# A macaron block on one core: x loaded in quarters, projection residues made earlier, the tails of two FFN stages reordered

## The chip, the core and the metric

The kernel runs on one core of one Trainium2 chip. Its time is the device time of one execution in microseconds (us), the median of several runs. The profile is one further execution, taken by the hardware profiler; its engines are PE (TensorE), DVE (VectorE), ACT (ScalarE), POOL (GpSimd) and SP (SyncE, which issues all DMAs). L12 is line 12 of the kernel before.

## What is computed

x has 2048 tokens of 128 features. Three residual steps follow one another: half a feed-forward network whose operands are rounded to FP4 in blocks of 16, an attention with 16 heads of 64, and the same half network again.

```python
x = y
x = x + 0.5 * ffn(layernorm(x), w_gate, w_up, w_down)
x = x + attn(layernorm(x), Wq, bq, Wk, bk, Wv, bv, Wo, bo)
x = x + 0.5 * ffn(layernorm(x), w_gate, w_up, w_down)

def fp4_linear(x, w):                       # q: each block of 16 scaled by max|.|/6, rounded to the FP4 grid
    return einsum('bsk,nk->bsn', q(x), q(w))
def ffn(x):                                 # 128 -> 352 -> 128
    return fp4_linear(silu(fp4_linear(x, w_gate)) * fp4_linear(x, w_up), w_down)
```

## The kernel before

Each engine has its own list of instructions, in an order written out by hand; semaphores join them, and an engine that waits holds up everything behind the wait in its list. The 2048 tokens are 16 tiles of 128 (x[:, t, :]).

**Start.** SP issues x as one DMA (L273), then the FFN weights, the three projection weights wq, wk and wv into wf, the biases bq and bk, and wo, bo and bv. DVE waits for all of x, makes the statistics of 16 tiles (L921, L799), their variance (L805) and, with a square root on ACT (square_root, L574), the inverse deviation (norm_root, L813 to L820). DVE then quantizes the FFN weights: block scales and codes (L929), rounded with the help of an Abs on ACT (L637; DVE L935 and on), until w_quant. PE transposes the quantized weights (L1115, L1120); ACT copies the gate/up part as gu_hi (L642), DVE takes what is left as gu_lo (L941). ACT casts wf to f16 as w_hi (L635) in between. DVE and POOL each apply the norm to half of x; codes_x makes the FP4 codes of some tiles, abs_x on ACT and round_x on DVE round them, and POOL scales them in pairs of tiles (scale_x, L429 to L436). ACT casts a pair's high half (cast_x, L597), POOL makes the low half (low_x, L442), PE transposes it (turn_x, L1139), ACT copies that (copy_x, L582).

**First FFN.** Eight groups of two tiles, group(s) g = 0 to 7: PE gate_up(g) (L1157), ACT silu(g) (L587), DVE gate(g) (L860), DVE codes_h(g) (L837, L871), ACT abs_h(g) (L601), DVE round_h(g) (L877, L882), POOL scale_h(g) (L450, L454; for the last group DVE's scale_last, L899), PE turn_h(g, 0 and 1) (L1171), ACT copy_h (L605), PE down(g) (L1182), DVE residual(g) (L888). The function groups(k) on ACT and on DVE and ffn(k) on PE interleave them, gate_up two groups ahead. For k = 0 ACT loads the Sqrt table in pass i = 5 (L620), and PE makes residue(0) after down(6).

**Transition to the projections.** residue(c) (L1124, two banks of 512 columns) gives what the f16 weights lost: wf minus w_hi / 256, by one f32 matmul (two records at L1128) and one f16 matmul (L1129) for each bank; ACT evicts it as w_lo (low_w, L611). After down(7) PE runs residue(1), transposes the second norm's x (turn_xn, L1213), runs residue(2), the output bias product (L1227), and differences of neighbouring quarters of x (turn_xd, L1236, L1238). ACT and DVE split each result into a high and a low f16 half (L664, L674 and L968, L972). Then eight rounds of q and k projections follow (project, L1249 to L1251), which ACT (L683 and on), DVE (L984 and on) and POOL (L484, L494) turn into halves that SP stores to DRAM; ACT's stage buffers are free again when an earlier store has landed.

**Attention.** PE scores (L1339), ACT Exp (L721), DVE and POOL splits, PE weighting (L1360, L1364); every eight steps ACT copies an output unit (copy_o, L731), 64 in all. After the last one ACT loads the Sqrt table (L757) and copies turned outputs for the output projection (L768).

**Second FFN.** DVE joins the projected quarters to x, normalizes and codes them (loop over b), and goes on with gate(8), codes_h(8), round_x(7) and groups(1). ACT runs copy_x(8), the last square root, the Silu table (L772), silu(8), copy_x(9), abs_x(7), two casts, silu(9), abs_h(8), copy_x(10) and groups(1).

## Time and profile before

| | before |
|---|---|
| runs (us) | 1238.14, 1238.81, 1241.41 |
| median (us) | 1238.81 |
| the profiled execution: its time, its span (us) | 1243.19, 1241.4 |
| busy share of the span: PE, DVE, ACT, POOL | 91%, 89%, 81%, 64% |
| granted PE clock, mean | 0.968 |

The span goes from the first to the last instruction. A row of a timeline reads: start in us, duration in us, engine, line, operation, output<-input with their shapes, and count; in square brackets the idle time of the engine just before it and what ended that. Instructions that overlap in the engine's pipeline can start a little before the one ahead has ended. A granted clock of 1.00 is 2.4 GHz, 0.50 is 1.2 GHz.

### The profile page before, as it was taken

What the parts mean: (1) busy time and instruction counts of PE and PEld (TensorE: products, weight loads), DVE (VectorE), ACT (ScalarE), POOL (GpSimd) and SP (SyncE); (2) the same over time, 40 slices, a digit from 0 to 9 for tenths busy, and PEclk for the clock granted to TensorE, in tenths of its full rate; (3) what the DMA queues carried; (4) which work ended last, traced back from release to release, by engine and by line L of the source; (5) the groups of instructions that cost most, each with busy time, mean ns of one, the idle gap of its engine ahead of it and who ended that gap; (6) DMA issues with size and microseconds to landing.
All of it is one profiled execution on the core that took longest, in us unless ns stands there. A gap on an engine that the chain in (4) does not pass through costs nothing.

```text
span 1241.4 us, 35485 instructions
## 1 busy us (share of the span) xinstructions
PE 1129.1 (91%) x14019; PEld 704.4 (57%) x14019; DVE 1107.8 (89%) x2074; ACT 1008.7 (81%) x1319; POOL 792.9 (64%) x911
## 2 busy tenths in 40 slices
PE   1579787699999999999999999999999999998766
PEld 0356332166666666666666666666666666667645
DVE  6787667599999999999999999999999999874787
ACT  3344666599999999999999999999999999776733
POOL 4651772057776777667776777677767776893541
PEclk9888999699999999999999999999999999999978
DMA  4000977624050505314050523325051422000000
GB/s 122 1 1 23 347 290 227 173 38 105 9 113 3 112 5 110 82 33 99 15 113 2 113 54 60 75 40 112 2 112 28 87 50 40 3 2 2 2 9 26
DMA packets 68709, 88.11 MB, mean 71 GB/s; under 512 B 42112, under 2 KB 51264, under 8 KB 68544
## 3 DMA queue, kind: packets, MB, share of 16 engines
q1 hardware_dynamic: 68544, 85.84, 28.2%
q8 instruction: 112, 1.84, 0.7%
q14 instruction: 53, 0.43, 0.1%
HBM read 58.36 MB, written 27.33 MB: 69 GB/s over the span
## 4 chain that ended last, share of the span: by engine, by line
PE 78%; DVE 9%; ACT 4%; POOL 4%; DMA 2%; issue 2%; SPq 1%; ACTq 0%; POOLq 0%; DVEq 0%
PE ps L1339 27%; PE ps L1360 20%; PE ps L1290 11%; PE ps L1364 9%; PE ps L1182 3%; POOL arena L517 2%; PE ps L1157 1%; DMA q_lo<-arena 1%; DVE arena L1041 1%; DVE arena L837 1%; PE ps L1426 1%; PE ps L1312 1%; ACT arena L605 1%; DVE arena L871 1%; DVE arena L1002 1%
## 5 line engine op out<-in xcount | busy, mean ns | idle before, releaser
L721 ACT ACTIVATE arena<-ps,shift 128x1024 f32<-128x1024 f32 x512 | 568.9, 1115 | 42.2 <-PE ps L1339 35.2
L1026 DVE TENSOR_TENSOR arena<-arena 128x768 f16<-128x768 f32 (+1 forms) x512 | 583.1, 1141 | 13.3 <-ACT arena L721 13.3
L517 POOL TENSOR_TENSOR arena<-arena 128x256 f16<-128x256 f32 (+1 forms) x512 | 337.5, 660 | 285.9 <-ACT arena L721 285.9
L1360 PEld LDWEIGHTS ps<-arena 128*128 128x128 bf16 x4096 | 358.9, 97 | 113.6 <-issue 78.8
L1339 PE MATMUL ps<-arena 64*128 64x512 f16 x3328 | 404.8, 378 | 0.4 <-DMA arena<-mrow 0.4
L1360 PE MATMUL ps<-arena 128*128 128x129 f16 x4096 | 397.6, 222 | 4.1 <-POOL arena L517 3.3
L1364 PE MATMUL ps<-arena 128*128 128x65 f16 x4096 | 387.7, 193 | 0.3 <-issue 0.3
L1002 DVE CUSTOM_DVE_ANT_0 arena<-ps,arena 128x512 f32<-128x512 f32 x512 | 349.6, 683 | 34.0 <-PE ps L1298 27.1
L1364 PEld LDWEIGHTS ps<-arena 128*128 128x128 f16 x4096 | 362.7, 98 | 0.5 <-issue 0.5
L702 ACT ACTIVATE arena<-ps 128x512 f32<-128x512 f32 x512 | 304.2, 594 | 40.9 <-PE ps L1290 26.8
L1339 PEld LDWEIGHTS ps<-arena 64*128 64x128 f16 x3328 | 161.5, 95 | 168.4 <-issue 3.8
L1290 PE MATMUL ps<-arena 64*128 64x512 f16 x512 | 198.1, 387 | 9.2 <-ACT arena L702 6.9
L1298 PE MATMUL ps<-arena 64*128 64x512 f16 x512 | 197.9, 387 | 1.4 <-DVE mx L1002 1.4
L531 POOL TENSOR_TENSOR arena<-arena 128x256 f32<-128x256 f32 x64 | 92.4, 1444 | 1.0 <-ACT arena L731 1.0
L1290 PEld LDWEIGHTS ps<-arena 64*128 64x128 f16 x512 | 47.9, 94 | 74.8 <-ACT arena L702 19.3
L542 POOL TENSOR_TENSOR arena<-arena 128x256 f16<-128x256 f32 x64 | 87.7, 1371 | 0.1
L535 POOL TENSOR_TENSOR arena<-arena 128x256 f32<-128x256 f32 x64 | 84.7, 1324 | 0.1
L539 POOL CAST arena<-arena 128x256 f16<-128x256 f32 x64 | 67.6, 1056 | 0.1
L484 POOL TENSOR_TENSOR arena<-arena 128x1024 f16<-128x1024 f32 x16 | 33.8, 2129 | 44.9 <-DVE arena L984 44.9
L1298 PEld LDWEIGHTS ps<-arena 64*128 64x128 f16 x512 | 47.9, 94 | 3.9 <-DVE mx L1002 2.5
L587 ACT ACTIVATE arena<-ps 128x704 f32<-128x704 f32 x16 | 12.1, 756 | 42.2 <-PE ps L1157 42.2
L1157 PE MATMUL ps<-gu_hi,arena 128*128 128x352 f16 x128 | 33.0, 368 | 11.4 <-DVE arena L860 7.6
(139 smaller groups left out, 1036.4 us busy)
## 6 DMA issues: line engine op xcount, KB each, us to landing
arena<-q_hi SPq DMA_DIRECT2D x64, 256.0 KB, 5.2
v_all<-arena SPq DMA_DIRECT2D x16, 516.0 KB, 2.7
arena<-v_all SPq DMA_DIRECT2D x16, 516.0 KB, 10.1
arena<-dk_hi SPq DMA_DIRECT2D x32, 256.0 KB, 4.1
arena<-q_lo SPq DMA_DIRECT2D x32, 256.0 KB, 6.1
arena<-dk_lo SPq DMA_DIRECT2D x32, 256.0 KB, 6.7
q_hi<-arena SPq DMA_DIRECT2D x8, 512.0 KB, 4.2
dk_hi<-arena SPq DMA_DIRECT2D x8, 512.0 KB, 3.7
```

The lines of the kernel that those rows point to most:

```text
L517: nc.gpsimd.tensor_tensor(pl[:, r, 0:n], pf[:, r, 0:n], pf[:, r, 0:n].bitcast(BF16)[:, 1::2], ALU.subtract).then_inc(split_p, 1)
L531: nc.gpsimd.tensor_tensor(o3, o4[:, :, 0:DK], o4[:, :, DK:2 * DK], ALU.add).then_inc(o_summed, 1)
L542: nc.gpsimd.tensor_tensor(o_lo[here], n3, o_hi[here], ALU.subtract).then_inc(olo_done, 1)
L702: nc.scalar.activation(rl[g % 2], ps[:, 6, :], ACT.Relu).then_inc(relu_done, 1)
L721: nc.scalar.activation(pf[:, s % RING, :].rearrange("p (b c) -> p b c", b=2), ps[:, 2 * (s % 2):2 * (s % 2) + 2, :], ACT.Exp, scale=DK ** ...
L1002: nc.vector.tensor_tensor_reduce(out=junk, in0=ps[:, 7, :], in1=rl[g % 2], scale=1.0, scalar=LOW, op0=ALU.add, op1=ALU.max, accum_out=mx[: ...
L1026: nc.vector.tensor_tensor(pl[:, r, n:2 * QW], pf[:, r, n:2 * QW], pf[:, r, n:2 * QW].bitcast(BF16)[:, 1::2], ALU.subtract).then_inc(split_ ...
L1290: nc.tensor.matmul(ps[:, 6, :], mq[0:DK, h % 2, n // 2 * P:(n // 2 + 1) * P], mk[0:DK, h % 2, n % 2 * QW:(n % 2 + 1) * QW], start=True, st ...
L1298: nc.tensor.matmul(ps[:, 7, :], mq[DK:P, h % 2, n // 2 * P:(n // 2 + 1) * P], mk[DK:P, h % 2, n % 2 * QW:(n % 2 + 1) * QW], start=True, st ...
L1339: last = nc.tensor.matmul(ps[:, 2 * (s % 2) + i, :], keys[rows, a, kt] if keys is not None else one[rows, :], moving[i][rows, a, q], start ...
L1360: nc.tensor.matmul(o, pf[:, r, cols].bitcast(BF16)[:, 1::2], vt, start=(k == 0 and i == 0 and q % 2 == 0), stop=False, skip_group_check=True)
L1364: last = nc.tensor.matmul(o[:, DK:VW], pl[:, r, cols], vt[:, DK:VW], start=False, stop=(k == STEPS - 1 and i == 1), skip_group_check=True)
```

## The change

- x is loaded by four DMAs, each with its own semaphore; DVE makes the statistics of a quarter when it lands. ACT loads the Sqrt table while x loads.
- ACT's cast of wf waits only for wq, wk and wv; the wait for bq and bk gets a semaphore of its own, in front of the first q activation on ACT and the first q work on DVE.
- residue(0) and residue(1) go to the head of PE's list, before the transposes of the FFN weights, into banks 6, 7 and 0, 1; ACT evicts them after its Silu table load. The first turn_x waits for both evictions. residue(2) goes behind down(7).
- POOL's low_x(0, 1) goes ahead of scale_x(0, 2).
- In the first FFN's tail the Sqrt table is loaded in pass i = 7 instead of i = 5.
- In the transition DVE applies the norm to the first eight tiles only after the second variance; PE's output bias product goes to bank 3 and ahead of the transposes; the difference transposes are interleaved with the others, and the last quarter's (turn_xn(3), turn_xd(3)) go behind three of the four first q projections; ACT's and DVE's splits follow that order.
- The Sqrt table after attention is loaded ahead of the last copy_o.
- In the second FFN gate(8) and codes_h(8) go ahead of the last quarter's codes_x; its abs_x goes behind abs_h(8), its round_x behind codes_h(9).

```diff
@@ -256,7 +257,8 @@
-        XD_BANK = (None, 4, 6, 7)
+        XD_BANK = (None, 4, 5, 7)
+        W_BANK = (6, 0, 6)
@@ -270,7 +272,8 @@
         def _(sp):
-            sp.dma_start(x[:, :, :], x_rows).then_inc(x_in, 16)
+            for c in range(UNITS):
+                sp.dma_start(x[:, 4 * c:4 * c + 4, :], x_rows[:, 4 * c:4 * c + 4, :]).then_inc(x_in[c], 16)
@@ -279,8 +282,8 @@
                 sp.dma_start(wf[:, i * E:(i + 1) * E], w).then_inc(p_in, 16)
-            sp.dma_start(bqk[:, 0:PAIRS], bq).then_inc(p_in, 16)
-            sp.dma_start(bqk[:, PAIRS:2 * PAIRS], bk).then_inc(p_in, 16)
+            sp.dma_start(bqk[:, 0:PAIRS], bq).then_inc(b_in, 16)
+            sp.dma_start(bqk[:, PAIRS:2 * PAIRS], bk).then_inc(b_in, 16)
@@ -461,8 +464,8 @@
             scale_x(0, 1)
+            low_x(0, 1)
             scale_x(0, 2)
-            low_x(0, 1)
@@ -607,7 +610,7 @@
                 act.wait_ge(w_resid, c + 1)
-                b = (1, 3, 6)[c]
+                b = W_BANK[c]
@@ -616,7 +619,7 @@
                         silu(g0 + i + 2)
-                    if k == 0 and i + 3 == PAIRS:
+                    if k == 0 and i + 1 == PAIRS:
@@ -630,13 +633,16 @@
             act.wait_ge(ident_ready, 2)
+            load_table(5, ACT.Sqrt)
             square_root(0, 0, T)
-            act.wait_ge(p_in, 16 * 5)
+            act.wait_ge(p_in, 16 * 3)
...
             load_table(0, ACT.Silu)
+            low_w(0)
+            low_w(1)
@@ -656,23 +662,26 @@
             square_root(1, 0, T - 2)
-            low_w(0)
-            low_w(1)
+            low_w(2)
...
+            def split_xd(c):
+                act.wait_ge(xdt_done, c)
+                nc.scalar.activation(xd_hi[:, (c - 1) * QW:c * QW], ps[:, XD_BANK[c], :], ACT.Copy
+                                     ).then_inc(xdhi_done, 1)
...
             split_xt(1)
-            low_w(2)
+            split_xd(1)
             split_xt(2)
+            split_xd(2)
             split_xt(3)
-            for c in range(1, 4):
-                act.wait_ge(xdt_done, c)
-                nc.scalar.activation(xd_hi[:, (c - 1) * QW:c * QW], ps[:, XD_BANK[c], :], ACT.Copy
-                                     ).then_inc(xdhi_done, 1)
+            split_xd(3)
+            act.wait_ge(b_in, 16 * 2)
@@ -752,9 +761,10 @@
                     if (j + 1) % STEPS == STEPS - 1:
+                        if last and j + 2 == PS:
+                            load_table(2, ACT.Sqrt)
...
-            load_table(2, ACT.Sqrt)
@@ -772,11 +782,11 @@
             copy_x(PAIRS + 1)
-            abs_x(7, T - 4, T)
...
             abs_h(PAIRS)
+            abs_x(7, T - 4, T)
@@ -908,6 +918,8 @@
                     codes_h(g0 + i + 1)
+                    if k and i == 0:
+                        round_x(7, T - 4, T)
@@ -917,8 +929,9 @@
-            dve.wait_ge(x_in, 16)
-            norm_stats(range(T))
+            for c in range(UNITS):
+                dve.wait_ge(x_in[c], 16)
+                norm_stats(range(4 * c, 4 * c + 4))
@@ -952,27 +965,38 @@
             norm_root(1, 0, T - 2)
-            norm_apply(0, T // 2, xn_b, xn_ready)
...
             norm_var(T - 2, T)
+            norm_apply(0, T // 2, xn_b, xn_ready)
+            norm_root(2, T - 2, T)
             norm_apply(T // 2, T - 2, xn_b, xn_ready)
-            norm_root(2, T - 2, T)
             norm_apply(T - 2, T, xn_b, xn_ready)
+            dve.wait_ge(bias_done, 1)
+            nc.vector.tensor_tensor(bo_all[:, :], bo_row[:, :], ps[:, 3, 0:D], ALU.add).then_inc(bias_added, 1)
...
                                  ).then_inc(ones_set, 1)
-            for c in range(4):
+
+            def low_xt(c):
...
                                         xt_hi[:, c * QW:(c + 1) * QW], ALU.subtract).then_inc(xlo_done, 1)
-            for c in range(1, 4):
+
+            def low_xd(c):
...
                                         xd_hi[:, (c - 1) * QW:c * QW], ALU.subtract).then_inc(xdlo_done, 1)
-            dve.wait_ge(bias_done, 1)
-            nc.vector.tensor_tensor(bo_all[:, :], bo_row[:, :], ps[:, 5, 0:D], ALU.add).then_inc(bias_added, 1)
+
+            low_xt(0)
+            low_xt(1)
+            low_xd(1)
+            low_xt(2)
+            low_xd(2)
+            low_xt(3)
+            low_xd(3)
+            dve.wait_ge(b_in, 16 * 2)
@@ -1094,12 +1118,12 @@
                 norm_apply(4 * b, 4 * b + 4, xn)
+                if b == UNITS - 1:
+                    gate(PAIRS)
+                    codes_h(PAIRS)
...
                     round_x(4 + b, 4 * b, 4 * b + 4)
-            gate(PAIRS)
-            codes_h(PAIRS)
-            round_x(7, T - 4, T)
@@ -1107,7 +1131,19 @@
+            def residue(c):
+
+                for n in range(2):
+                    b, cols = W_BANK[c] + n, slice((2 * c + n) * QW, (2 * c + n + 1) * QW)
+                    nc.tensor.matmul(ps[:, b, :], ident[:, :], wf[:, cols], start=True, stop=False)
+                    last = nc.tensor.matmul(ps[:, b, :], minus16[:, :], w_hi[:, cols], start=False, stop=True)
+                last.then_inc(w_resid, 1)
...
             pe.wait_ge(ident_ready, 5)
+            pe.wait_ge(p_in, 16 * 3)
+            pe.wait_ge(whi_done, 1)
+            residue(0)
+            residue(1)
@@ -1121,19 +1157,13 @@
-            def residue(c):
-
-                for n in range(2):
-                    b, cols = (1, 3, 6)[c] + n, slice((2 * c + n) * QW, (2 * c + n + 1) * QW)
-                    nc.tensor.matmul(ps[:, b, :], ident[:, :], wf[:, cols], start=True, stop=False)
-                    last = nc.tensor.matmul(ps[:, b, :], minus16[:, :], w_hi[:, cols], start=False, stop=True)
-                last.then_inc(w_resid, 1)
...
                     pe.wait_ge(xt_ready, g)
+                else:
+                    pe.wait_ge(wsplit, 2)
@@ -1199,11 +1229,6 @@
                     down(g0 + i)
-                    if k == 0 and i == PAIRS - 2:
-                        pe.wait_ge(p_in, 16 * 5)
-                        pe.wait_ge(whi_done, 1)
-                        pe.wait_ge(mul_done, PAIRS)
-                        residue(0)
@@ -1214,21 +1239,16 @@
-            residue(1)
-            turn_xn(0)
-            pe.wait_ge(wsplit, 1)
-            turn_xn(1)
+            pe.wait_ge(h_neg, PAIRS)
             residue(2)
-            turn_xn(2)
...
             pe.wait_ge(bv_spread, 1)
-            pe.wait_ge(res_done, PAIRS)
+            pe.wait_ge(mul_done, PAIRS)
             for c in range(PAIRS):
-                last = nc.tensor.matmul(ps[:, 5, 0:D], bv_wide[:, c, :], wo_sb[:, c, :], start=(c == 0),
+                last = nc.tensor.matmul(ps[:, 3, 0:D], bv_wide[:, c, :], wo_sb[:, c, :], start=(c == 0),
...
             last.then_inc(bias_done, 1)
-            pe.wait_ge(wsplit, 2)
-            turn_xn(3)
@@ -1239,10 +1259,13 @@
+            turn_xn(0)
+            turn_xn(1)
             turn_xd(1)
-            pe.wait_ge(wsplit, 3)
+            turn_xn(2)
+            pe.wait_ge(res_done, PAIRS)
             turn_xd(2)
-            turn_xd(3)
+            pe.wait_ge(bias_added, 1)
@@ -1257,6 +1280,10 @@
                     if c == 0:
+                        if b == 3:
+                            turn_xn(3)
+                            pe.wait_ge(wsplit, 3)
+                            turn_xd(3)
```

## Rows read from the trace of the kernel before

**Rows 1.** Page, part 4: the chain that ended last, by engine.

```profile
PE 78%; DVE 9%; ACT 4%; POOL 4%; DMA 2%; issue 2%; SPq 1%; ACTq 0%; POOLq 0%; DVEq 0%
```

**Rows 2.** Instructions of L731 (copy_o): durations min/median/max in ns, first and last start.

```profile
L731 ACT ACTIVATE arena<-ps x64: 600/601/602, 262.1 to 1127.2; 128x516 f32<-128x516 f32 x64
```

**Rows 3.** Timeline of DVE, the start.

```profile
7.54 3.19 DVE L799 BATCH_NORM_STATS2 stats<-x 128x6 f32<-128x128 f32 x16 [7.54 <-DMA x<-in_y]
...
14.68 0.25 DVE L820 RECIPROCAL ln_s<-ln_s 128x16 f32<-128x16 f32 x1
...
21.35 1.33 DVE L935 SCALAR_TENSOR_TENSOR arena<-arena 128x1120 f32<-128x1120 f32 x1
...
28.72 0.89 DVE L941 SCALAR_TENSOR_TENSOR gu_lo<-ps,gu_hi 128x704 f16<-128x704 f32 x1
...
45.94 0.89 DVE L860 SCALAR_TENSOR_TENSOR arena<-ps,arena 128x704 f32<-128x704 f32 x1 [2.07 <-ACT arena L587]
```

**Rows 4.** Timeline of ACT, the start.

```profile
12.22 1.28 ACT L574 ACT_TABLE_LOAD   x1 [12.22 <-DVE ln_s L807]
...
15.18 2.76 ACT L635 ACTIVATE arena<-arena 128x3072 f16<-128x3072 f32 x1 [1.44 <-DMA arena<-in_bk]
19.15 1.14 ACT L637 ACTIVATE arena<-arena 128x1120 f32<-128x1120 f32 x1 [1.21 <-DVE arena L929]
...
27.51 0.74 ACT L642 ACTIVATE gu_hi<-ps 128x704 f16<-128x704 f32 x1
```

**Rows 5.** Timeline of POOL, the start.

```profile
36.86 1.06 POOL L429 TENSOR_SCALAR arena<-arena 128x256 f32<-128x256 f32 x1 [0.16 <-POOL arena L436]
...
39.39 0.67 POOL L442 TENSOR_TENSOR arena<-arena 128x256 f16<-128x256 f32 x1
```

**Rows 6.** Timeline of ACT, from the first FFN's tail to the projections.

```profile
83.68 1.28 ACT L577 ACT_TABLE_LOAD   x1
...
105.81 1.02 ACT L611 ACTIVATE arena<-ps 128x1024 f16<-128x1024 f32 x1 [2.83 <-PE ps L1129]
...
118.21 2.35 ACT L683 ACTIVATE arena<-ps,arena 128x1024 f16<-128x1024 f32 x2 [0.76 <-PE ps L1251]
...
148.73 2.12 ACT L683 ACTIVATE arena<-ps,arena 128x1024 f16<-128x1024 f32 x2 [5.94 <-DMA q_lo<-arena]
```

**Rows 7.** Timeline of PE, the first FFN's tail.

```profile
96.56 1.91 PE L1128 MATMUL ps<-arena,ident 128*128 128x512 f32 x2
...
102.02 1.60 PE L1182 MATMUL ps<-wd_t,arena 128*128 128x128 f32 x12 [0.64 <-ACT arena L605]
103.46 1.02 PE L1128 MATMUL ps<-arena,ident 128*128 128x512 f32 x2
```

**Rows 8.** Timeline of SP's queue, the start.

```profile
7.76 0.43 SPq L281 DMA_DIRECT2D arena<-in_wv_t  x1
```

**Rows 9.** DMA issues: xcount, KB each, median us from issue to landing.

```profile
arena<-in_wv_t SPq DMA_DIRECT2D x1, 512.0 KB, 5.7
```

**Rows 10.** Stretches: us, PE busy (xcount), granted PE clock, DMA share, GB/s.

```profile
98.00:100.00 2.00, 2.00 (x4) 0.50 0.00 0
```

**Rows 11.** Timelines of DVE and of PE, the second FFN's last group.

```profile
1224.73 0.89 DVE L860 SCALAR_TENSOR_TENSOR arena<-ps,arena 128x704 f32<-128x704 f32 x1
...
1237.11 1.60 PE L1182 MATMUL ps<-wd_t,arena 128*128 128x128 f32 x12 [0.58 <-ACT arena L605]
```

**Rows 12.** Timeline of DVE: gates of groups 2, 3 and 7.

```profile
51.87 0.89 DVE L860 SCALAR_TENSOR_TENSOR arena<-ps,arena 128x704 f32<-128x704 f32 x1
...
60.29 0.89 DVE L860 SCALAR_TENSOR_TENSOR arena<-ps,arena 128x704 f32<-128x704 f32 x1 [1.47 <-ACT arena L587]
...
84.25 0.89 DVE L860 SCALAR_TENSOR_TENSOR arena<-ps,arena 128x704 f32<-128x704 f32 x1
```

**Rows 13.** Timeline of ACT: the last output copy of attention.

```profile
1127.17 0.60 ACT L731 ACTIVATE arena<-ps 128x516 f32<-128x516 f32 x1 [3.66 <-PE ps L1364]
```

**Rows 14.** Timeline of DVE: the second gate of the second FFN.

```profile
1186.41 0.89 DVE L860 SCALAR_TENSOR_TENSOR arena<-ps,arena 128x704 f32<-128x704 f32 x1 [1.16 <-ACT arena L587]
```

More of the change, by code:

```diff
@@ L92, in macaron_kernel @@
         wd_t = sb("wd_t", [P, FC, D], F32)
-        warm = sb("warm", [P, 4], F32)
+        warm = sb("warm", [P, 8], F32)
         stats = sb("stats", [P, T, 6], F32)
```

4 lines of the change are left out of this document (2 added, 2 removed).

## The prediction

> **What bounds the kernel now.** I read the page first: the chain that ended last runs through PE for 78% of the span [rows 1]. The long attention stage makes that share: its 64 output copies start from 262.1 to 1127.2, 13.73 us apart in the mean, at 0.60 us each [rows 2]. The change leaves that loop alone, except for one table load after its last Exp, so its share says nothing about this edit. What counts are four short stages around it: the start up to the first FFN's second group, that FFN's tail with the transition to the projections, the end of attention, and the start of the second FFN. For each I took the timeline engine by engine and asked which wait ends last.
>
> At the start that is DVE: it waits for x until 7.54, then computes 3.19 us of statistics, waits for a table load on ACT, and runs almost unbroken from 14.68 to 28.72 [rows 3, 4]. Then POOL's order holds: the low half of x's second pair (39.39) stands behind the scaling of the third pair (36.86) [rows 5], and DVE's gate of group 1 waits 2.07 us for what follows from it [rows 3]. In the tail, a table load (83.68) delays ACT's copies [rows 6], and residue 0 occupies PE from 96.56 while the last group's transposes stand behind it [rows 7].
>
> **The start.** Three quarters' statistics run while x still loads. If the last quarter lands when the whole did, 0.8 of the 3.19 us remain: 2.4 saved (0 if all quarters land together, 3.2 if the last comes early). The square-root table's 1.28 us [rows 4] move under the load, where ACT has nothing else. So the norm's root, at 14.68, comes 3.7 earlier, at 11.0, and DVE's weight codes and POOL's half of the norm with it.
>
> Not all of that arrives. ACT's cast of the projection weights (15.18, 2.76 us) stands ahead of the weights' Abs (19.15, 1.14 us) [rows 4]. It no longer waits for the biases (that wait goes to the first q activation, long after they land) but still for wv, issued at 7.76 [rows 8] and landed 5.7 later [rows 9], at 13.5; three more issues ahead of it, 0.47 us each from start to start, put it at 13.5 to 14.9. I take 14.2, the middle: cast until 17.0, Abs until 18.1. DVE's first rounding of the weights, at 21.35 [rows 3], then starts at 18.1: 3.25 earlier.
>
> Then the new work: residues 0 and 1 now precede the FFN weights' transposes on PE, and their two evictions (1.02 us each, after 105.81 [rows 6]) precede the gate/up weights' copy on ACT. At the low clock (granted 0.50, 1.2 GHz, while residue 0 ran [rows 10]) one residue is twice 1.91 plus a short f16 matmul, some 4.2 us; at the high level (2.4 GHz) it is half of that, 2.15 [rows 7]. From 17.0 the two end between 21.3 and 25.5. PE has been idle until then, so the first is at the low level as at 96.56; after such a stretch of work the clock had risen by 102.02 [rows 7], so I take 24.2, nearer to the low end. One more eviction (1.0), a cast (0.4, an estimate from the copy's 0.74) and the copy (0.74 [rows 4]) let DVE start the low weights at 26.4 instead of 28.72: 2.35 earlier (3.25 if DVE alone limits it, 1.0 if everything is at the low clock). What DVE gained is thus partly turned into a wait behind PE and ACT; the cover is gone from the moment the transposes are late, and every us more on PE costs one.
>
> POOL's swap brings the second low half from 39.39 to about 37.2; the 2.07 us for which DVE's gate waited [rows 3] go with it, no more, since DVE's own rounding is next. The scaling that is moved back is wanted only by group 2. Start: 2.35 + 2.07, **4.5 saved** (2.5 to 5.5).
>
> One rule of the Trainium skill speaks against the quarters: "DMA: Bandwidth & Descriptors", section Bandwidth, advises batching transfers to 1 MiB or more, and its Anatomy section gives a fixed 2.0 us for each. By that, as an estimate, quarters paid one behind the other would land 6 us later. Here wv, the third of three 512 KB loads issued 0.47 us apart, landed 5.7 us after its issue [rows 9], so their fixed parts overlap; the sum goes by that row.
>
> **Tail and transition.** Residues 0 and 1 leave PE here, and the table load goes behind the last copies of group 6, where ACT waits for group 7's transposes. The second FFN's last group shows this order already, with neither: its gate at 1224.73, its down product done at 1237.11 + 1.60, 14.0 us later [rows 11]. Group 7's gate at 84.25 [rows 12] plus 14.0 gives 98.2, against 102.02 + 1.60 = 103.6 [rows 7]. DVE's extra statistics fall into its waits there. From 103.6 to ACT's first q activation at 118.21 [rows 6] it is 14.6 us, and PE is busy throughout. Residue 1 goes (2.15), three projection groups (1.9, nine f16 matmuls at some 0.21) now come ahead of the last difference transposes: 98.2 + 14.6 - 2.2 + 1.9 = 112.5. DVE's norm steps are now late next: its two root chains, sixteen applies and the output bias' addition still stand ahead of what PE wants, for which I add 0.8 as an estimate (0 to 2). The q activation starts at 113.3: **4.9 saved** (3.0 if residue 2 falls to the low clock, 6.5 if the down products rise from it). In the new order ACT's first q activation and DVE's work behind it stand after the last difference's split, so the early q products gain nothing by themselves.
>
> **End of attention.** ACT is idle for 3.66 us before the last output copy (1127.17) [rows 13]; a table load of 1.28 with its 0.2 fits there, instead of behind that copy where the first copies of the output projection stood behind it. **1.4 saved** (1.0 to 2.9: less idle time on PE may also spare it a low clock).
>
> **Second FFN's start.** Gate and codes of its first group go ahead of x's last codes (2.0 us of DVE). So the next gate/up product starts 2.0 earlier, and the second gate, at 1186.41 after a wait of 1.16 us for its silu [rows 14], loses that wait and the 0.7 us rounding of x that stands ahead of it: 1184.6. The postponed rounding goes behind group 1's codes; POOL's scaling of the seventh pair waits for it, no earlier than before, but is wanted only groups later. **1.8 saved** (0.5 to 2.0).
>
> **Sum.** 4.5 + 4.9 + 1.4 + 1.8 = 12.6. The profiled execution's 1243.19 us (span 1241.4) becomes 1230.6; it stands 4.4 above the median of the runs, 1238.81, which becomes **1226.2**.
>
> **Rivals.**
> - The clock falls otherwise. From 51.87 to 60.29 one group took 8.4 us, while the four up to 84.25 took 6.0 each [rows 12]; one low stretch thus costs 2.5. One more, with the residues all low (1.3) and a low transition (1.9), gives 1231.9; one fewer, with the transition high, gives 1219 to 1222. For it: four stages get other gaps. Against: no row tells where. 0.12 each way.
> - The gains of the first half are swallowed by the stores. ACT waits 5.94 us for q's store at 148.73 [rows 6]; if those stores ended at their old time, only 1.4 + 1.8 stay: 1235.6. Against: the first store follows the first q activation, and the wait is between stores. 0.06.
> - The change does not do what it says at the start: the quarters land one behind the other, as by the rule named above. With x 6 us later and 2.4 + 1.28 saved, the root comes 2.3 later than now; POOL's swap gives 2.1 back: start 0, total 8.1, 1230.7. Against: the overlap in [rows 9]. 0.03.
> - Slower: attention's steps settle at another length, since its engines enter it in other phases. 63 steps; from 0.20 us more a step the saving is gone, at 0.26 it is 1242.6. Against: all engines move together, and 13.73 us holds from the first copy to the last [rows 2]. 0.04.
>
> **How the numbers follow.** The forecast's own case, 1222 to 1231, has 0.63. The range for 8 in 10, with the bounds of the residues, the DVE waits and the clock either way, is 1219 to 1233. About 0.3% (3.7 us) is what a measurement can tell: faster than 1235.1 in the forecast, both clock cases and the serial quarters, 0.90; within it, the swallowed gain, 0.06; slower 0.04.
>
> **What would show it.** DVE's root near 11.0 and its first rounding of the weights near 18.1; residue 1 ended before 25.5 with the transposes right behind; gate 1 near 41.4; the Sqrt load before ACT's copies of group 7 with no one waiting; the first q activation 9.4 earlier, near 108.8; the output copies still 13.73 apart; the second FFN's second gate 12.6 earlier. It is wrong if wv lands after 15, if PE's transposes stand idle behind a residue beyond 26, or if DVE waits in the transition for PE's late transposes.

## The result and the profile after

The changed kernel takes **1226.93 us** in the median (1225.24 to 1229.81, four runs), against 1238.54 for the kernel before on the same chip: ratio 0.9899, 95% interval 0.9884 to 0.9915. The prediction was 1226.2, between 1219 and 1233, faster. Run twice more beside the experiments, the changed kernel took 1227.92 and 1225.67; all its twelve runs have a median of 1226.8, the 25 runs of the kernel before beside them one of 1239.8. The profiled execution after takes 1229.81 us (span 1228.0): 13.4 less in the span than the one before, where the sum said 12.6. The kernel before was profiled once, in an execution as long as the longest of its 25 runs (1243.19 us; they go from 1235.58 to 1243.54), and the profiled execution after is the longest of the twelve; so the 13.4 compares two long executions, and every stretch of before rests on one.

The table cuts the profiled executions at places that every version has. The first two columns and the last are times from the span's start; the others are lengths of a stretch, so a shift further ahead does not enter. "Root" is the last reciprocal of the first norm on DVE, "gate 1" the gate of the first FFN's second group, "gate 7" that of its last group, "q" the first q activation on ACT, "copy" the last output copy, "join" the first statistics of the second FFN's norm (the expectations call it the second norm), "gate (2)" the second gate of the second FFN, "end" the end of the last residual on DVE.

| version | root | gate 1 | root to gate 7 | gate 7 to q | q to copy | copy to join | join to gate (2) | gate (2) to end | end |
|---|---|---|---|---|---|---|---|---|---|
| before | 14.68 | 45.94 | 69.57 | 33.96 | 1008.96 | 15.15 | 44.09 | 52.76 | 1239.17 |
| after | 10.41 | 42.14 | 68.77 | 29.16 | 1009.35 | 12.19 | 42.10 | 53.79 | 1225.77 |
| after, second profile | 10.18 | 41.26 | 68.13 | 29.17 | 1009.30 | 12.19 | 42.11 | 52.04 | 1223.12 |
| after, third profile | 10.72 | 41.27 | 67.53 | 28.25 | 1009.15 | 12.19 | 42.11 | 51.49 | 1221.44 |
| x whole | 13.19 | 43.02 | 66.81 | 28.28 | 1010.03 | 12.20 | 41.91 | 54.07 | 1226.49 |
| POOL's old order | 10.64 | 42.88 | 70.15 | 28.75 | 1007.34 | 12.20 | 42.11 | 51.35 | 1222.54 |
| residues in the tail | 10.41 | 41.30 | 67.87 | 32.73 | 1008.79 | 12.19 | 42.11 | 51.46 | 1225.56 |
| tail's table early | 9.88 | 41.45 | 68.54 | 32.81 | 1009.29 | 12.18 | 42.12 | 51.46 | 1226.28 |
| table behind last copy | 10.27 | 41.31 | 68.01 | 28.26 | 1009.39 | 15.19 | 42.10 | 54.00 | 1227.22 |
| old second FFN | 10.70 | 41.03 | 67.30 | 28.38 | 1009.16 | 12.19 | 44.12 | 52.70 | 1224.55 |
| transposes first | 10.72 | 41.78 | 68.67 | 27.15 | 1007.60 | 12.19 | 42.10 | 51.52 | 1219.95 |
| residue in the gap | 10.06 | 40.80 | 67.71 | 28.27 | 1009.08 | 12.20 | 42.11 | 54.01 | 1223.44 |
| transposes and root first | 10.17 | 41.43 | 68.30 | 27.45 | 1009.06 | 12.19 | 41.92 | 53.79 | 1222.88 |
| all three | 10.79 | 41.13 | 67.32 | 28.37 | 1008.44 | 12.19 | 42.08 | 52.00 | 1221.19 |

Two columns are steady to about 0.2 us in every version that leaves their stretch alone: copy to join and join to gate (2). The others are not: from root to gate 7, gate 7 to q and gate (2) to the end the changed kernel's own three executions differ by 1.2, 0.9 and 2.3 us, and from q to the copy all versions by 2.7. Verdicts on a single term therefore go by its stretch, those on the total by the runs.

**The start.** DVE's timeline after (start, duration, engine, line, operation; in brackets the idle time and what ended it):

```profile
3.81 1.71 DVE L809 BATCH_NORM_STATS2 stats<-x 128x6 f32<-128x128 f32 x8 [3.81 <-DMA x<-in_y]
6.05 1.75 DVE L809 BATCH_NORM_STATS2 stats<-x 128x6 f32<-128x128 f32 x8 [0.53 <-DMA x<-in_y]
...
10.41 0.25 DVE L830 RECIPROCAL ln_s<-ln_s 128x16 f32<-128x16 f32 x1
...
17.92 1.33 DVE L948 SCALAR_TENSOR_TENSOR arena<-arena 128x1120 f32<-128x1120 f32 x1 [0.74 <-ACT arena L641]
...
26.40 0.89 DVE L954 SCALAR_TENSOR_TENSOR gu_lo<-ps,gu_hi 128x704 f16<-128x704 f32 x1 [1.63 <-ACT gu_hi L648]
...
40.53 1.69 DVE L863 SCALAR_TENSOR_TENSOR arena<-arena 128x1024 f32<-128x1024 f32 x1 [1.38 <-ACT arena L594]
42.14 0.88 DVE L870 SCALAR_TENSOR_TENSOR arena<-ps,arena 128x704 f32<-128x704 f32 x1
```

Against [rows 3]: all statistics are done at 7.80, only 0.26 after x as a whole used to land; the root comes 4.27 earlier, the weights' first rounding 3.43, the low half of the gate/up weights 2.32 (26.40, as predicted to the tenth), and gate 1 3.80. The wait of 2.07 at gate 1 is gone, but a new one of 1.38 stands ahead of x's rounding. ACT and PE in the same stretch:

```profile
14.10 2.76 ACT L639 ACTIVATE arena<-arena 128x3072 f16<-128x3072 f32 x1 [4.63 <-DMA arena<-in_wv_t]
...
24.32 1.02 ACT L614 ACTIVATE arena<-ps 128x1024 f16<-128x1024 f32 x1 [1.66 <-PE ps L1139]
...
25.55 0.75 ACT L648 ACTIVATE gu_hi<-ps 128x704 f16<-128x704 f32 x1
```

```profile
17.00 2.04 PE L1138 MATMUL ps<-arena,ident 128*128 128x512 f32 x2 [17.00 <-ACT arena L639]
...
21.40 1.59 PE L1138 MATMUL ps<-arena,ident 128*128 128x512 f32 x2
...
23.05 1.02 PE L1138 MATMUL ps<-arena,ident 128*128 128x512 f32 x2
...
24.12 0.77 PE L1151 MATMUL ps<-ident,arena 128*128 128x128 f32 x6
```

PE starts the residues at half speed (two records of 512 columns in 2.04 us), gets faster in the third bank and has its full speed in the fourth (1.02). The residues end at 24.1, the weights' transposes stand right behind, their copy on ACT at 25.55 behind the second eviction, and DVE waits 1.63 for it: the chain that the prediction drew. And SP's queue, with the landing of what it issues (KB each, median us from issue to landing):

```profile
0.72 2.08 SPq L276 DMA_DIRECT2D x<-in_y  x4
...
7.20 0.43 SPq L284 DMA_DIRECT2D arena<-in_wv_t  x1
```

```profile
x<-in_y SPq DMA_DIRECT2D x4, 256.0 KB, 3.9
...
arena<-in_wv_t SPq DMA_DIRECT2D x1, 512.0 KB, 6.9
```

Three issues more did not move wv's issue back: it stands at 7.20, earlier than in [rows 8], since in the kernel before the issue behind x's one DMA took 2.23 us (1.71 to 3.94) and here none ahead of wv's takes more than about 0.5. But wv lands 6.9 later instead of 5.7 [rows 9], so the cast starts at 14.10, the middle of the predicted 13.5 to 14.9 by another way.

**Tail and transition.** ACT, PE and DVE after, around the table load, the last three down products and q:

```profile
87.14 1.28 ACT L580 ACT_TABLE_LOAD   x1
...
90.78 0.92 ACT L608 ACTIVATE arena<-ps 128x384 f32<-128x384 f32 x2 [2.14 <-PE ps L1201]
...
108.34 2.11 ACT L692 ACTIVATE arena<-ps,arena 128x1024 f16<-128x1024 f32 x2
```

```profile
80.33 2.73 PE L1212 MATMUL ps<-wd_t,arena 128*128 128x128 f32 x12 [0.70 <-ACT arena L608]
...
87.18 2.93 PE L1212 MATMUL ps<-wd_t,arena 128*128 128x128 f32 x12 [1.09 <-ACT arena L608]
...
91.75 1.60 PE L1212 MATMUL ps<-wd_t,arena 128*128 128x128 f32 x12 [0.58 <-ACT arena L608]
93.19 1.02 PE L1138 MATMUL ps<-arena,ident 128*128 128x512 f32 x2
```

```profile
106.69 0.69 DVE L984 TENSOR_TENSOR arena<-ps,arena 128x512 f16<-128x512 f32 x1 [1.38 <-ACT arena L669]
...
109.55 2.48 DVE L1008 TENSOR_SCALAR arena<-ps,arena 128x1024 f32<-128x1024 f32 x2 [0.38 <-ACT arena L692]
```

After the table load ACT still waits 2.14 for the transposes: nobody waits for the load, unlike [rows 6]. From gate 7 to the last down product's end it is 14.2 us (91.75 + 1.60 less 79.18; predicted 14.0), from there to q 15.0 (predicted 15.1). The waits of DVE for which the prediction added 0.8 are there: 0.51 for the last root (at 98.77), 1.38 in the split. Tail and transition save 4.80 together, predicted 4.9.

**End of attention and second FFN.** ACT, then DVE:

```profile
1114.05 1.28 ACT L580 ACT_TABLE_LOAD   x1
...
1117.69 0.60 ACT L740 ACTIVATE arena<-ps 128x516 f32<-128x516 f32 x1 [2.15 <-PE ps L1390]
1118.19 1.94 ACT L778 ACTIVATE arena<-ps 128x1024 f16<-128x1024 f32 x2
1120.58 2.13 ACT L778 ACTIVATE arena<-ps 128x1024 f16<-128x1024 f32 x2 [0.46 <-PE ps L1433]
```

```profile
1171.98 0.89 DVE L870 SCALAR_TENSOR_TENSOR arena<-ps,arena 128x704 f32<-128x704 f32 x1
```

The load lies in the idle time of [rows 13], of which 2.15 of the 3.66 are left; the copies for the output projection follow the last output copy at once. The second gate has no wait left and stands 14.4 earlier than in [rows 14]. The loop between is what it was: the 64 output copies run from 252.6 to 1117.69, 13.73 apart, as in [rows 2].

### The profile page after: what moved, and what is told of

Its sections match the earlier page's. It is cut to its first block, busy times and chain, and to the rows that moved or that the text cites. A ratio compares the mean times of both kernels' runs of the same rounds, so it can differ in the third digit from the quotient of the medians.

```text
span 1228.0 us, 35487 instructions
## 1 busy us (share of the span) xinstructions
PE 1127.3 (92%) x14019; PEld 702.3 (57%) x14019; DVE 1107.8 (90%) x2074; ACT 1009.3 (82%) x1320; POOL 790.2 (64%) x911
## 4 chain that ended last, share of the span: by engine, by line
PE 77%; DVE 7%; ACT 5%; POOL 5%; DMA 3%; issue 2%; SPq 1%; POOLq 0%; DVEq 0%; ACTq 0%
PE ps L1365 28%; PE ps L1386 20%; PE ps L1316 11%; PE ps L1390 9%; PE ps L1212 3%; POOL arena L520 2%; DMA q_lo<-arena 1%; PE ps L1187 1%; DVE arena L1065 1%; PE ps L1338 1%; ACT arena L608 1%; DVE arena L1026 1%; PE ps L1452 1%; DVE arena L881 1%; ACT ps L604 1%
## 5 line engine op out<-in xcount | busy, mean ns | idle before, releaser
L432 POOL TENSOR_SCALAR arena<-arena 128x256 f32<-128x256 f32 x16 | 20.5, 1279 | 36.0 <-DVE arena L863 19.0
```

## The experiments

All experiments start from the changed kernel. In the stages outside the loop PE's level differs from execution to execution, so each is read in its own stretch first, then in the total. The changed kernel was run again beside the first three and beside the last three; the four between (from the tail's table to the transposes first) have only the kernel before beside them and are compared by their ratios to it. Three parts of the change were not undone singly: the early Sqrt load, the cast's shorter wait, and the new order of norm and differences in the transition.

**The changed kernel again** (no edit).

> The changed kernel unaltered, as the measure for the runs beside it. Both theories: 1226 to 1229 us, some 11 to 12.5 below the kernel before. The theory of the waits (each stage gives what its last wait gave up) expects the same stage times as in the profile of after: first rounding of the weights near 17.9, gate 1 near 42.1, first q activation near 108.3. The rival, that a good part of the gain is where the low stretches of the PE clock happened to fall, expects these places to differ by 2 us or more between two executions of the same kernel.

1227.92 us (1227.16 to 1228.94), ratio 0.9899. The three places that were named come 0.9 earlier (17.00, 41.26 and 107.48): more than the theory allows, less than the rival's 2 us. ACT's cast begins at 13.18, since wv landed 0.9 sooner; from gate 7 to gate (2) the stretches repeat. The stretch from gate (2) to the end is 1.75 shorter: the last down product there takes 1.60 instead of 2.93.

**x in one DMA.**

```diff
-            for c in range(UNITS):
-                sp.dma_start(x[:, 4 * c:4 * c + 4, :], ...).then_inc(x_in[c], 16)
+            sp.dma_start(x[:, :, :], x_rows).then_inc(x_in[0], 16)
...
-            for c in range(UNITS):
-                dve.wait_ge(x_in[c], 16)
-                norm_stats(range(4 * c, 4 * c + 4))
+            dve.wait_ge(x_in[0], 16)
+            norm_stats(range(T))
```

> After, but x in one DMA again, one wait, one group of statistics. The theory of the waits: the norm's root comes some 2.9 later (10.4 to 13.3), but most of that is swallowed, because in after the weights' rounding waits 0.74 for ACT's cast behind wv, and DVE's low weights wait 1.63 for the residues on PE: DVE would reach the low weights at about 27.2 instead of 26.4. Cost 0.8 us (0.3 to 1.3). The rival, that DVE's statistics bind the start by themselves, expects the full 2.9 at gate 1 and in the total.

1228.81 us (1228.59 to 1230.57), 0.9 above the changed kernel beside it: the theory's 0.8, not the rival's 2.9. DVE's start in this version:

```profile
7.40 3.19 DVE L808 BATCH_NORM_STATS2 stats<-x 128x6 f32<-128x128 f32 x16 [7.40 <-DMA x<-in_y]
...
13.19 0.25 DVE L829 RECIPROCAL ln_s<-ln_s 128x16 f32<-128x16 f32 x1
...
27.27 0.89 DVE L952 SCALAR_TENSOR_TENSOR gu_lo<-ps,gu_hi 128x704 f16<-128x704 f32 x1
```

The quarters are worth 3.0 us at the root (13.19 against 10.18) and 1.75 at the low half (27.27 against 25.52), where DVE now has no wait: 1.26 of the gain goes into the wait behind PE and ACT. Against the first profile, where wv landed later, only 0.87 is left at the low half (27.27 against 26.40). The cast begins at 13.88, within what the changed kernel itself shows (13.18 to 14.37 in its three profiles), so the extra issues cost wv nothing. This version keeps the early Sqrt load: from DVE's start to the root it takes 5.79, against 7.14 in [rows 3], so that load is worth 1.35 there.

**POOL's old order.**

```diff
-            low_x(0, 1)
             scale_x(0, 2)
+            low_x(0, 1)
```

> After, but POOL scales the third pair of x ahead of the second pair's low half again. The theory of the waits: turn_x(1) moves from 35.7 back by one scaling, 2.6 us, and gate 1 from 42.1 to about 44.0, since DVE's own rounding ends at 42.1 now: cost 1.9 us (1.5 to 2.6). The rival, that the order on POOL does not matter because DVE's codes are what gate 1 waits for, expects 0 to 0.3.

1227.05 us (1225.96 to 1230.91): no cost in the total, a miss. In its stretch the theory holds: gate 1 comes 1.6 later (42.88 against 41.26) with a wait of 1.75 for its silu, gate 7 2.5 later, q 2.06 later. Then q to copy takes 1007.34 instead of 1009.30, and the last output copy stands where it stood. The difference lies in the value stage (the value projections between those of q and k and attention's loop), behind its first eviction on ACT: up to that eviction this version takes 0.4 longer, from it to the last copy 2.4 less. Rows of ACT around the wait for a q store, of this version and of the changed kernel beside it:

```profile
140.23 2.12 ACT L692 ACTIVATE arena<-ps,arena 128x1024 f16<-128x1024 f32 x2 [6.04 <-DMA q_lo<-arena]
```

```profile
138.17 2.12 ACT L692 ACTIVATE arena<-ps,arena 128x1024 f16<-128x1024 f32 x2 [6.05 <-DMA q_lo<-arena]
```

The wait for the store moves with q (6.04 and 6.05), so the stores swallow nothing here. The first value eviction comes at 167.39 and 164.90. PE's granted clock from 164 to 172 is 1.00 in this version and 0.79 in the run beside it. In the changed kernel's third profile (below) it is 1.00 as well, and from the first value eviction to the first output copy it takes 85.09 there, against 86.68 in the run beside this version and 84.27 here. Of all 14 profiled executions, the five with a low stretch of the clock there take 86.7 to 87.2, the nine without 84.3 to 85.2. So 1.6 of the 2.4 is a low stretch of the clock that comes and goes in the changed kernel itself, and no answer to POOL's order; what sets the other 0.8 stays open.

**Both residues back in the tail.**

```diff
-            residue(0)
-            residue(1)
...
+                    if k == 0 and i == PAIRS - 2:
+                        residue(0)
...
+            residue(1)
             residue(2)
```

> After, but residues 0 and 1 are made where they were, the first after down(6), the second after down(7), in banks 1 to 4; everything else stays. The theory of the waits: at the start DVE no longer waits for the residues (low weights at about 24.8 instead of 26.4, gate 1 about 1.0 to 1.6 earlier); in the tail residue 0 stands 4.2 us at the low clock ahead of group 7's transposes, and residue 1 another 2.15 behind down(7): first q activation some 5.7 later from gate 7 on. Net cost 4.3 us (3 to 6). The rival, that DVE's norm chain binds the transition anyway, expects the residues' 6.3 us on PE to be hidden down to 2 or less, so that with the start's gain the net is 0 to 1.

The evictions on ACT go back with them, behind the first square root of attention's norm. 1229.2 us (1227.74 to 1229.62), 1.3 above the changed kernel beside it: between the two. Gate 1 stays where it was (41.30 against 41.26), but wv landed later here (cast at 13.86, not 13.18). Counted from DVE's first rounding of the weights, the start is shorter without the residues: the low half follows after 7.31 without a wait, not 8.51, and gate 1 after 23.62, not 24.26; so they cost 0.6 there. In the tail they cost more: gate 7 to q takes 32.73, 3.6 more. PE's timeline there:

```profile
88.48 1.44 PE L1138 MATMUL ps<-arena,ident 128*128 128x512 f32 x2
...
92.49 1.60 PE L1206 MATMUL ps<-wd_t,arena 128*128 128x128 f32 x12 [0.63 <-ACT arena L608]
...
98.23 1.95 PE L1249 MATMUL ps<-wo_sb,arena 128*128 128x128 f32 x16
```

Residue 0 takes 2.6 here, as the clock rises in it (1.44, then 1.02 for its two banks), not the 4.2 that two slow banks would. Last down product and bias product come 1.6 and 3.75 later than in the run beside it (90.89, 94.48): residue 0 holds up the first, residue 1 the second as well. At the last copy this version is 3.0 late, at the end 2.4; its runs show 1.3 in the total.

**The tail's table early.**

```diff
-                    if k == 0 and i + 1 == PAIRS:
+                    if k == 0 and i + 3 == PAIRS:
```

> One part undone: in the first FFN's tail the square-root table is loaded where the kernel before loads it, ahead of the copies of group 6's hidden rows, instead of behind them. Nothing else differs from the changed kernel. Theory (the load stood on the path): ACT's copies of group 6 come 1.3 later, PE's down product of group 6 and the last ones with them, and the first q activation about 1.3 later (1.0 to 2.7), near 108.8 to 110 instead of 107.5 to 108.3; the total follows by 1.3 or, as with the undone POOL order, by less, down to nothing, if the value stage takes up the shift. Rival (without the residues in the tail the load is hidden in either place): first q activation within 0.4 of the changed kernel's.

1229.07 us (1227.4 to 1230.33), ratio 0.9911 (0.9886 to 0.9935), against 0.9899, 0.9899 and 0.9887 of the changed kernel: the intervals overlap, so the stretch has to tell. There the price is 3.6, above the range: gate 7 to q takes 32.81 (29.16 and 29.17 in the first two profiles of the changed kernel). ACT, then PE:

```profile
77.85 1.28 ACT L580 ACT_TABLE_LOAD   x1
```

```profile
79.87 0.88 PE L1201 MATMUL ps<-ident,arena 128*128 128x128 f32 x3 [2.38 <-ACT arena L608]
81.33 2.93 PE L1212 MATMUL ps<-wd_t,arena 128*128 128x128 f32 x12 [0.58 <-ACT arena L608]
...
93.17 2.93 PE L1212 MATMUL ps<-wd_t,arena 128*128 128x128 f32 x12 [0.58 <-ACT arena L608]
95.88 1.44 PE L1138 MATMUL ps<-arena,ident 128*128 128x512 f32 x2
```

The load costs its 1.4 on ACT, and 1.75 is PE's clock. PE waits 2.38 for the copies, and from there to the first bank of residue 2 it runs slowly: the last down product, at 1.60 in the changed kernel, takes 2.93, the bank 1.44 instead of 1.02. From 91 to 97 the granted clock is 0.52 here and 1.00 in the first profile of the changed kernel. The remaining 0.5 was not traced.

**The table behind the last output copy.**

```diff
-                        if last and j + 2 == PS:
-                            load_table(2, ACT.Sqrt)
...
+            load_table(2, ACT.Sqrt)
```

> One part undone: the square-root table is loaded behind the last output copy again, so that the first copies of the output projection's transposes stand behind it on ACT. Theory as predicted (only the load itself): the copies for the output projection begin 1.4 later after the last output copy (1.9 instead of 0.5), and the second norm's first statistics stand 13.6 behind that copy instead of 12.2. Rival (the gap on PE is what counts: it puts the output projection's products at the low level): the statistics stand some 15.1 behind the copy, as in the kernel before (1142.32 less 1127.17), so 2.9 later, and PE's matmuls there take about twice as long at first. Total +1.4 against +2.9.

1229.7 us (1227.79 to 1231.29), ratio 0.9912 (0.9883 to 0.994). Copy to join takes 15.19, 3.0 more: the rival's 2.9, not the theory's 1.4. ACT, and the stretches of that time (us, then busy us of PE, PEld, DVE, ACT and POOL, granted PE clock, DMA share, GB/s):

```profile
1115.93 0.60 ACT L740 ACTIVATE arena<-ps 128x516 f32<-128x516 f32 x1 [3.66 <-PE ps L1389]
1116.55 1.28 ACT L580 ACT_TABLE_LOAD   x1
...
1117.95 1.92 ACT L777 ACTIVATE arena<-ps 128x1024 f16<-128x1024 f32 x2
1120.79 1.02 ACT L777 ACTIVATE arena<-ps 128x1024 f16<-128x1024 f32 x1 [0.92 <-PE ps L1432]
1122.93 1.02 ACT L777 ACTIVATE arena<-ps 128x1024 f16<-128x1024 f32 x1 [1.11 <-PE ps L1432]
```

```profile
1115.00:1120.00 5.00, 2.77 (x48) 2.56 (x46) 0.18 (x1) 3.91 (x5) 3.08 (x6) 0.97 0.02 5
1120.00:1124.00 4.00, 4.00 (x40) 3.60 (x37) 0.00 (x0) 2.05 (x2) 0.00 (x0) 0.62 0.00 0
```

Behind the load PE has little to do (2.77 of 5 us), then the clock is granted at 0.62 in the mean over 4 us, most of them at the lower of its two levels (1.2 and 2.4 GHz), and ACT's copies come 2.1 apart. In the changed kernel the granted clock there is 1.00 and two copies come every 2.4.

The Trainium skill ("ScalarE: Activation LUTs", section "What ACT_TABLE_LOAD costs") gives 1.28 us for the load and another 1.38 for a drain with every switch. The load agrees with the row; the drain does not show, for the first copy starts 1.40 after the load's start (1117.95 less 1116.55, the 0.20 of the warming activation among it). The other 1.6 of this term is PE's.

**The old second FFN.**

```diff
+            abs_x(7, T - 4, T)      # ahead of the silu again
...
-                if b == UNITS - 1:
-                    gate(PAIRS)
-                    codes_h(PAIRS)
...
+            gate(PAIRS)
+            codes_h(PAIRS)
+            round_x(7, T - 4, T)
```

> One part undone: in the second FFN the gate and the codes of its first group stand behind x's last codes again, on DVE and ACT in the old order. Theory: the second gate comes 1.8 to 2.0 later behind the second norm's first statistics (44.3 instead of 42.5), and the end as well: total +1.8 to 2.0. Rival (PE's clock takes it back): the longer gap between the first groups only moves the low stretch, so the second gate is 2 later but the eighth within 0.7, total +0 to +0.7.

1228.4 us (1226.25 to 1228.6), ratio 0.9902. Join to gate (2) takes 44.12, 2.0 more, as the theory says, and DVE shows the old wait of 1.16 for the silu; the eighth gate stands 82.38 behind the join, against 80.63, 80.66 and 79.48 in the changed kernel's three profiles, so 1.7 to 2.9 later: the clock does not take it back before then. The total alone could not tell this: it is 1.6 over the median of the twelve.

**The last transposes first.**

```diff
+            turn_xn(3)
+            pe.wait_ge(wsplit, 3)
+            turn_xd(3)
...
-                        if b == 3:
-                            turn_xn(3)
-                            pe.wait_ge(wsplit, 3)
-                            turn_xd(3)
```

> A step further than the change: in the transition the last quarter's transposes for the norm and for the difference go ahead of all projections, as soon as the output bias has been added, instead of behind three groups of them. Theory (the prediction's 1.9: the first q activation stands behind the last difference's split, so products ahead of the transposes only delay it): DVE's low half of the last difference comes 1.6 to 1.9 earlier, and the first q activation as well, near 106 instead of 107.5 to 108.3. Rival: the split of the last difference is bound by DVE's and ACT's own work there, so the activation moves by under 0.5. The total: the theory gives -1.6, or, if the value stage takes up shifts of 2 us as it did with the undone POOL order, between 0 and -1.6.

**1224.05 us** (1222.48 to 1224.46), ratio 0.9869 (0.9846 to 0.9892): its four runs lie below all twelve of the changed kernel, which was not run beside it. From the output bias product on PE to q it takes 11.46, against 13.0 in the changed kernel (95.34 to 108.34): 1.5 less, just short of the theory's 1.6 to 1.9 and far from the rival's 0.5. ACT there:

```profile
106.54 2.33 ACT L692 ACTIVATE arena<-ps,arena 128x1024 f16<-128x1024 f32 x2 [0.78 <-PE ps L1277]
```

Now q waits 0.78 for PE's first product instead of standing behind the last split. The profiled execution also has one of the two shortest stretches from q to the copy (1007.60), so of the 5.8 between the two profiled executions' ends only some 1.5 belong to the edit.

**The changed kernel a third time** (no edit), beside the three that follow.

> The changed kernel as it is, beside the three that follow. Expected: 1226 to 1229 us, the first q activation 28.2 to 29.2 behind the gate of group 7, the last output copy 1009 to 1010 behind that activation, the second norm's first statistics 12.2 behind that copy.

1225.67 us (1225.52 to 1226.49), ratio 0.9887: 0.3 below the range, the three stretches within it. Here PE stays fast longer in the tail: the down product of group 5 takes 1.60 instead of 2.73, and gate 7 to q 28.25 instead of 29.16. At the start it gets fast sooner: the second bank of the residues takes 1.43 (in the first profile 1.91, and the third 1.59), DVE waits 0.41 for the gate/up weights instead of 1.63, and gate 1 follows 23.07 behind the first rounding instead of 24.22. So the longer wait behind the residues cost the first profile about 1.1 at gate 1.

**The second residue in the gap.**

```diff
-            residue(1)                    # head of PE's list
...
+                if k == 0:                # behind gate_up(0)
+                    pe.wait_ge(wsplit, 1)
+                    residue(1)
```

> One part changed: of the two residues that the start holds, the second goes behind the first group's gate/up products, in the gap in which PE waits for the next codes, and its eviction behind ACT's casts of x; the first stays where the change puts it. Theory (the start came out 0.7 short because DVE waits 1.6 for the gate/up weights' copy, which stands behind two residues and two evictions): the low half of the gate/up weights begins 7.3 to 7.5 behind DVE's first rounding of the weights, with no wait, instead of 8.5, and gate 1 follows 23.1 to 23.6 behind that rounding instead of 24.2; total -0.6 to -1.1. Rival (the residues hold PE's clock up for the first products, so what DVE gains the products lose at the low level): the low half as in the theory, but gate 1 24.2 or more behind the rounding; total 0 to +1.

1227.53 us (1225.35 to 1228.23), against 1225.67 beside it: no gain in the total. The start is best compared with the second profile, where the cast began at about the same time (13.18, here 13.23). The low half comes at 24.50 without a wait, 1.0 earlier than there and 7.45 behind the first rounding, as in the theory. Half of that is left at gate 1 (40.80 against 41.26): 23.75 behind the rounding, between theory and rival. PE's first gate/up product starts at half speed, and DVE waits 0.22 for its silu and 0.82 for ACT ahead of x's rounding. Against the third profile, whose gate 1 follows after 23.07 with both residues in place, nothing is gained. The end is 2 later than there by the last stretch alone (54.01 from gate (2) to the end against 51.49).

**The transposes first, and the last root ahead of the first split.**

```diff
-            split_xt(0)
             square_root(2, T - 2, T)
+            split_xt(0)
```

> The last quarter's transposes ahead of the projections, as in the run before, and on ACT the last quarter's square root ahead of the first quarter's split, for which DVE waited 0.5. Theory: a further 0.3 to 0.5 off the first q activation (26.6 to 26.8 behind the gate of group 7 instead of 27.1); total 1223 to 1224, against 1227 to 1228 for the changed kernel. Rival (the split that now stands behind the root delays PE's second projection group and with it ACT's and DVE's later splits): no further gain, total 1224 to 1225.

1223.62 us (1221.89 to 1226.94), ratio 0.9872. DVE's wait of 0.72 for the root is gone, and from the bias product to q it takes 11.28, 0.2 less than without this edit: short of the theory's 0.3 to 0.5. Behind gate 7 q comes after 27.45, no earlier than without it, since here the down product of group 5 takes 2.73 and in the run before 1.60. The total lies in the theory's range but cannot be told from 1224.05.

**All three.**

> All three together: the second residue behind the first group's products, the last transposes ahead of the projections, the last root ahead of the first split. If the parts add, the first q activation comes at 104.9 to 105.7 and the total is 1222 to 1224, 3 to 5 less than the changed kernel; if the residue in the gap gains nothing, it stands with the kernel that has the other two. Rival (PE's clock falls in another place when the start has less work on PE): 1225 to 1227.

1223.96 us (1222.66 to 1225.24), ratio 0.9868; q at 106.48, not 105: in this execution the last down product takes 2.93, and gate 7 to q 28.37, though the bias product to q takes only 10.5. No more than with the transposes first alone. The twelve runs of the three versions that have the transposes first have a median of 1223.9, 2.9 under the changed kernel's twelve; ten of them are below its lowest. Side by side, the last two versions against the changed kernel's third runs, it is 1.9; the stretch from the bias product to q gave these two 1.7 and 2.5.

## Why the prediction was right, step by step

**What bounds the kernel** held: the loop is untouched, 63 steps of 13.73, and the change is worth what its four short stages give. The rival of longer steps and that of the serial quarters fell.

**The start**: 4.5 predicted at gate 1 (its terms, 2.35 and 2.07, make 4.4), 3.8 measured, 4.7 in the second and third profile. Every step of it is in the rows: the root 11.0 (10.41), the first rounding 18.1 (17.92), the low half 26.4 (26.40), gate 1 41.4 (42.14). The step that was mis-sized is POOL's: its 2.07 was taken whole and gave 1.5 in the first two profiles (what gate 1 gained beyond the low half), because a longer wait for ACT (1.38, before 0.50) and a slower rounding (1.69, before 1.23) took the place of part of it; undone, the order costs 1.6 at gate 1. That the residues would delay DVE behind PE was right (a wait of 1.63), and the 0.9 booked for it (3.25 down to 2.35) was of the right size: gate 1 follows the first rounding 0.6 sooner without the residues, and 1.1 sooner in the third profile. By gate 7 the saving is 5.07, since the longest step between two gates, 8.42 from group 2 to 3 before, is 7.06 from group 1 to 2 here: the clock falling otherwise, which was a rival.

**The quarters** gave 3.0 at the root, not the 2.4 booked: the last quarter did not land when the whole did (7.54, and 7.40 undone) but by 6.9, as all statistics end at 7.80 and its own four take some 0.87 of that. The rule of the Trainium skill named in the prediction ("DMA: Bandwidth & Descriptors", sections Bandwidth and Anatomy) would have put x later, not earlier; both sections describe DMAs that GpSimd issues, and x's are issued by SP.

**The transition**: 4.9 predicted, 4.80 measured (5.71 in the third profile), by both halves (14.0 and 15.1 against 14.2 and 15.0). Undone singly, the residues are worth 3.6 there and the table 3.6; less the 1.5 that the last transposes' new place costs that makes 5.7. The 0.9 above the measured is no more than what the clock moves in this stretch of one kernel (28.25 to 29.17), and about half of the table's 3.6 is PE's clock. The remark that early q products gain nothing by themselves was right and was the way to a faster kernel: the 1.9 that was only booked as a cost is 1.5 to be had back.

**The end of attention**: 1.4 predicted, 2.96 measured. The prediction put the spared low clock into its upper bound (2.9) and took the load alone. The experiment settles it: the rival's 2.9 came, since behind the load PE had been busy for only 2.77 of 5 us and its next 4 us ran at 0.62. Rows of the kernel before would have told it: ACT's copies there come 2.1 apart, where later in the stage two come in 2.4, and the granted clock is 0.57 (columns of the stretch as above):

```profile
1131.83 1.02 ACT L768 ACTIVATE arena<-ps 128x1024 f16<-128x1024 f32 x1 [0.72 <-PE ps L1407]
1133.96 1.02 ACT L768 ACTIVATE arena<-ps 128x1024 f16<-128x1024 f32 x1 [1.11 <-PE ps L1407]
```

```profile
1131.00:1135.00 4.00, 4.00 (x39) 3.55 (x37) 0.00 (x0) 2.15 (x3) 0.00 (x0) 0.57 0.00 0
```

**The second FFN's start**: 1.8 predicted, 1.99 measured; undone, 2.0.

**The carry.** The sum took every shift as carried to the end. From q to the last copy 0.4 was lost (1009.35 against 1008.96), and in the second FFN 1.0 (53.79 against 52.76), by a slow last down product. Together: 5.07 + 4.80 - 0.39 + 2.96 + 1.99 - 1.03 = 13.4 against 12.6. One term was short by 1.6, the others within 0.6, and 1.4 was given back where nothing was expected, so that the total came out this close is in part luck. The 1.0 at the end belongs to that one execution: in the other two profiles the stretch takes 0.7 and 1.3 less than before, and the whole saves 16.1 and 17.7 against the one long profile of before. The runs say 11.6 beside the result and 13.0 over all of them. The swallowing by the stores did not happen (the wait behind q moved from 148.73 to 139.03, with q).

## What to carry to other kernels

Put a table load, a cast or a late residue where its engine waits for something else anyway, and price it on the engine that waits for it: here a load of 1.4 us cost 3.0 and 3.6, about half of it because PE ran at the low level after the gap. When several edits feed one wait, undo them singly, and look at their stretch, not only at the total. And where a moved product is only "no gain by itself", look for what stands behind it: turning that order round gave another 1.5 us at once.

## What the runs showed of the hardware

- Four DMAs of 256 KB issued back to back (2.08 us in all) fed DVE from 3.81 on and were all there by 6.9 (by 6.7 and 7.2 in the other two profiles); the one of 1 MB was there by 7.54 and 7.40.
- The landing of one load at the start, wv, varies by 1.2 us between executions of one kernel (cast at 14.10, 13.18 and 14.37). Gate 1 followed it in the second (42.14, then 41.26), not in the third (41.27), where PE got fast one bank sooner.
- PE's level in short stages differs between executions of one kernel: the down product of group 5 took 2.73, 2.73 and 1.60 in three, the last one of the second FFN 2.93, 1.60 and 1.60. The Trainium skill ("TensorE: Matmul & The Clock Gate", Part 1) says that the number of slow matmuls after a start varies from run to run; these rows agree, and show it in the middle of a kernel as well.
- At the start PE's first products take twice their later time (2.04 and 1.02) while the column of the granted clock reads 1.00: the trace's first record of the clock in this execution starts at 22.55 (at 20.36 in the third profile), about where the products get fast, so ahead of it the 1.00 stands for no record and the level is to be read from the durations (a stretch of the changed kernel, same columns as above):

```profile
17.00:19.00 2.00, 2.00 (x3) 0.78 (x4) 1.26 (x3) 1.98 (x3) 0.87 (x2) 1.00 0.00 0
```
